# A new order of the first and last rounds, a convolution as band matrices, and a signal for every score

## The chip, the cores and the metric

One core of one Trainium2 chip runs the whole program. A time is the device time of one execution in microseconds (us). Most executions of a kernel agree within 0.3%.

## What is computed

32 sequences of 256 tokens, 128 features each, go through six residual steps.

```python
x = L0_attn_dense                                  # (32, 256, 128) f32
x = x + 0.5 * int8_ffn(layernorm(x), rhs)          # rows and columns quantised to int8, 128x128
x = x + L0_attn(layernorm(x), ...)                 # see below
x = x + 0.5 * int8_ffn(layernorm(x), rhs)
x = x + 0.5 * moe(layernorm(x), router_w, w0, w1, wo)   # top 2 of 8 experts, hidden size 688, gelu(w0 x) * (w1 x)
x = x + L1_attn(layernorm(x), wq, bq, wu, bu)      # 16 heads of 8, q = k = v, 256 x 256 scores a head
x = x + 0.5 * moe(layernorm(x), ...)                # the same mixture of experts once more

def L0_attn(dense, ...):
    # only sequence 0 of the Nystrom attention is used, by all sequences
    q, k, v = heads(dense @ qkv_w)                 # 8 heads of 64
    out = attn1 @ (pinv(attn2) @ (attn3 @ v))      # 32 landmarks; pinv: 6 Newton iterations
    out = out + conv1d(v, conv_w)                  # along the tokens, 33 taps a head, the same for its 64 features
    enc = (out @ out_w + out_b)[0] + dense
    alpha = softmax(segment_sum(adj_vals * scores[adj_rows, adj_cols], adj_rows))   # 16384 edges, 256 x 256 scores
    xl = alpha[:, None] * (dense @ wv_w + wv_b);  sw = sigmoid(-xl) ** 2
    return xl * 2 * sw + 2 * enc * (1 - sw)

# moe: logits = x @ router_w over groups of 1024 tokens; each token goes to its two best experts if they
# have room (256 places an expert), by a running count; the outputs are added with their gates.
```

## The kernel before

The 8192 tokens are 8 groups of 1024, held in SBUF as `X`. Five programs run, one for each engine: TensorE (PE), VectorE (DVE), ScalarE (ACT), GpSimd (POOL) and SyncE (SP); semaphores order them. Each engine works strictly in the order of its program.

*Phase 1* (48 to 279 us) does the first int8 FFN for each group, and beside it builds one-hot columns of the edges (`edges_*`, 16 a group). Ahead of it stand the loads: those of `flat` (L290 to L300) go out on the ACT queue, and the eight of conv_w among them are broadcast to 64 partitions each.

*The B stage* (279 to 445 us, `b_pe`, `b_act`, `b_dve`) is the Nystrom attention of sequence 0. Its pseudo-inverse (L1445 to L1470 on TensorE) is a ring: TensorE makes a product, VectorE makes `U` of it (L1704), three times an iteration, then `Z` (L1708). The convolution runs on VectorE as 132 taps on `vTp`, the values turned, each of four 128x256 tiles: 12 ahead of the loop (L1686, L1690), and five behind each of the four VectorE steps of an iteration (`taps`, L1697). The turned values are four extra matmuls (L1368) and a copy (L1512). The end of the stage is `alpha` (L1735).

*The rounds.* Then a pipeline over groups runs in rounds −2 to 10, 3 to 5 as a hardware loop. Round i does the attention (L1_attn) of group i−1, in 64 slots, then the second mixture of experts, `m1`, of group i−2, and then the first, `m0`, of group i+1; each is 24 slots, three an expert. Light work is put into the slots by `Beside`: `put((slot, f))` runs f after the heavy work of that slot. The light kinds are `e` (gated update from alpha), `q` (int8 FFN), `r0`/`r1` (routing, which ends in scatter indices `sidx`), `c0`/`c1` (combine), `a` (the attention front: normalise, turn, `afront_*`).

What the change touches in the rounds:

- `FILL = (-1, 0, 1)` (L1819): in these rounds there is no `m1`, and the light work that would stand there is put by hand by `fill` (L1890, L2013, L2128). Some of it that has no slot is kept in `left` and done bare at the next round's opening.
- `opening(R)` (L1837), rounds 1 and 2: the ten parts of an attention's first piece (`first`: eight scores, the maxima, the values) all run at slot 0, ahead of the attention. In other rounds they stand at `FIRST_SCORES` (L1817), slots 4 to 22 of the `m0` experts before it.
- `late` (L1845): in round 8 the routing `r1` of the last group is squeezed into slots 9 to 23 of the experts of group 6.
- The store of a finished group on SP (L2281 to L2286) is put at slot 0 of the attention's SP program, where it waits for that group's combine; behind it in SP's order stand the loads of the dispatched rows (`experts_open_sp`, `experts_sp`, L922).
- POOL issues scatters (`scatter_pool`, L717), gathers (`gather_pool`, L734), the gated product `e_pool` (L578) and, in round −2, the constant fills `ones_pool` (L2209 to L2214).
- `SEP = scored(4)` = 18 (L948): the first 18 of an attention's 64 scores signal `a_s1` one by one, and VectorE's row maxima (L1076, `maxima`) wait for that. The others wait for `a_slot`, the signal of the later shifted score (L1177) by which that score is done for certain.

A shifted score is a score again (L1172) less the row shift (L1177) that VectorE has made from the maxima (L1089); ScalarE takes its exponential (L1127). The front of an attention goes DVE L971 to L973, POOL L1040, SP stores to DRAM (L1020), SP loads (L1004), first score (L1154).

## Time and profile before

| | us |
|---|---|
| three runs | 2799.16, 2806.60, 2807.06; median 2806.6 |
| the profiled execution's own time | 2800.89 |
| its span | 2799.2 |
| TensorE matmul busy | 2124.0 (76%) |
| VectorE busy | 1531.5 (55%) |
| ScalarE busy | 1239.5 (44%) |
| GpSimd busy | 640.6 (23%) |
| mean granted clock of TensorE | 0.874 |

The busy share is a mean over stages with different limits, so the stretches below are read one by one. A granted clock of 1.00 is 2.4 GHz, 0.50 is 1.2 GHz. In the timelines a row is the start, the time and the line of an instruction or of a run of equal ones (x is their count), and in brackets the engine's idle time before it with what ended it.

### The profile page before, as it was taken

The numbers are of one execution on the slowest core, as the hardware profiler recorded it, in microseconds if no ns is written. First come the engines' busy times: TensorE is split into PE (matmuls) and PEld (weight loads), VectorE is DVE, ScalarE is ACT, GpSimd is POOL, SyncE is SP. The second block draws the span as 40 slices with busy tenths as digits, with TensorE's granted clock in tenths as the row PEclk, the third lists the DMA queues.
The fourth block names the chain that finished last, engine by engine and source line by source line (L and its number), as shares of the span: only waits on it lengthen the run. The fifth ranks groups of instructions, "written<-read, shape, count | busy, mean of one in ns | idle before, by whom it ended". The sixth has DMA issues, their size and how long they took to land.

```text
span 2799.2 us, 42978 instructions
## 1 busy us (share of the span) xinstructions
PE 2124.0 (76%) x13556; PEld 1584.4 (57%) x13556; DVE 1531.5 (55%) x4338; ACT 1239.5 (44%) x2623; POOL 640.6 (23%) x654
## 2 busy tenths in 40 slices
PE   2667563387777887998798789879988998868845
PEld 1455352265554655775586568647756865635634
DVE  4887484354474375557556565566474366265311
ACT  3766202353343355545554464445454444334411
POOL 2111002313022033123222322222233232112132
PEclk9876855598887989999999999999999999869967
DMA  8000000001211211311231113122222322312011
GB/s 234 3 0 0 1 0 0 22 24 44 61 43 44 66 47 50 74 53 52 54 84 50 45 51 86 53 57 57 70 52 59 84 60 55 70 37 52 28 45 38
DMA packets 228510, 140.37 MB, mean 50 GB/s; under 512 B 117073, under 2 KB 206284, under 8 KB 228306
## 3 DMA queue, kind: packets, MB, share of 16 engines
q1 hardware_dynamic: 173264, 84.55, 12.2%
q0 software_dynamic: 16928, 34.72, 4.3%
q10 hardware_dynamic: 38114, 18.53, 2.3%
q8 instruction: 109, 1.79, 0.3%
q14 instruction: 95, 0.78, 0.1%
HBM read 81.50 MB, written 57.15 MB: 50 GB/s over the span
## 4 chain that ended last, share of the span: by engine, by line
PE 46%; DVE 11%; issue 7%; ACT 6%; DMA 1%; SPq 1%; POOL 1%; another core or an unknown queue 1%; ACTq 0%; DVEq 0%; POOLq 0%
PE PS L898 14%; PE PS L866 9%; PE PS L1191 4%; PE PS L1177 4%; PE PS L1154 4%; PE PS L1172 3%; DVE AR L1076 2%; DVE xnT L1253 1%; PE PS L901 1%; ACT AR L1127 1%; PE PS L857 1%; PE PS L1139 1%; PE PS L666 1%; PE PS L876 1%; ACT AR L827 1%
## 5 line engine op out<-in xcount | busy, mean ns | idle before, releaser
L898 PE MATMUL PS<-AR,W 128*128 128x256 f32 x2560 | 639.5, 397 | 32.1 <-DVE AR L785 22.2
L785 DVE TENSOR_TENSOR AR<-AR,PS 128x512 f32<-128x512 f32 (+1 forms) x384 | 229.0, 597 | 651.9 <-ACT AR L827 514.7
L898 PEld LDWEIGHTS PS<-AR,W 128*128 128x128 f32 x2560 | 486.2, 199 | 106.2 <-DVE AR L785 18.4
L1127 ACT ACTIVATE AR<-PS 128x512 f32<-128x512 f32 x512 | 304.9, 600 | 427.8 <-PE PS L1177 380.4
L1076 DVE TENSOR_REDUCE AR<-PS 128x2 f32<-128x512 f32 x512 | 340.9, 689 | 223.7 <-PE PS L1177 118.8
L827 ACT ACTIVATE AR<-PS 128x512 f32<-128x512 f32 (+1 forms) x384 | 200.9, 524 | 529.0 <-PE PS L898 417.0
L866 PE MATMUL PS<-AR,WO 128*128 128x256 f32 (+1 forms) x1536 | 380.9, 390 | 0.0
L866 PEld LDWEIGHTS PS<-AR,WO 128*128 128x128 f32 (+1 forms) x1536 | 283.3, 191 | 78.0 <-issue 42.5
L1154 PE MATMUL PS<-AR 128*128 128x256 bf16 x1024 | 216.0, 301 | 73.9 <-DVE AR L1076 55.2
L1172 PE MATMUL PS<-AR 128*128 128x256 bf16 x1024 | 211.8, 291 | 47.7 <-ACT AR L1127 28.7
L1177 PE MATMUL PS<-AR,pick 96*128 96x256 bf16 x1024 | 210.1, 288 | 43.6 <-DVE AR L1089 41.6
L734 POOL DMA_INDIRECT AR<-YE,gidx x128 | 128.0, 1000 | 378.8 <-ACT AR L1127 342.7
L734 POOL DMA_INDIRECT AR<-YE,gidx1c x128 | 128.9, 1007 | 356.6 <-issue 247.3
L717 POOL DMA_INDIRECT XE<-xn,sidx x128 | 127.2, 994 | 332.3 <-ACT AR L1127 225.4
L1345 PE MATMUL PS<-AR 128*128 128x256 bf16 x768 | 135.1, 347 | 80.7 <-ACT AR L1604 58.0
L717 POOL DMA_INDIRECT XE<-AR,sidx x128 | 128.5, 1004 | 271.9 <-DVE AR L785 146.8
L1154 PEld LDWEIGHTS PS<-AR 128*128 128x128 bf16 x1024 | 100.1, 121 | 149.5 <-DVE AR L1076 97.3
L1191 PE MATMUL PS<-AR 128*32 128x256 f32 x2048 | 152.3, 419 | 8.3 <-ACT AR L1127 8.3
L1345 PEld LDWEIGHTS PS<-AR 128*128 128x128 bf16 x768 | 90.9, 124 | 118.7 <-ACT AR L1604 63.4
L1172 PEld LDWEIGHTS PS<-AR 128*128 128x128 bf16 x1024 | 107.0, 119 | 88.7 <-ACT AR L1127 55.4
L1177 PEld LDWEIGHTS PS<-AR,pick 96*128 96x128 bf16 x1024 | 102.3, 103 | 67.3 <-DVE AR L1089 53.5
L857 PE MATMUL PS<-ident,AR 128*128 128x128 f32 x256 | 56.4, 304 | 97.5 <-issue 46.8
(348 smaller groups left out, 2936.6 us busy)
## 6 DMA issues: line engine op xcount, KB each, us to landing
AR<-XE SPq DMA_DIRECT2D x128, 128.0 KB
YE<-AR ACTq DMA_DIRECT2D x128, 128.0 KB
AR<-QD SPq DMA_DIRECT2D x384, 32.0 KB
QD<-AR SPq DMA_DIRECT2D x8, 768.0 KB, 5.2
AR<-KD SPq DMA_DIRECT2D x64, 96.0 KB
W<-in_L_ffn_w_kernel_dram SPq DMA_DIRECT2D x2, 2560.0 KB, 13.7
OD<-AR SPq DMA_DIRECT2D x128, 36.0 KB
X<-in_L_attn_dense_dram SPq DMA_DIRECT2D x8, 512.0 KB, 4.1
```

What stands on the lines that cost most here:

```text
L717: pool.indirect_dma_start(rows_of(p, g), bass.IndirectOffsetOnAxis(ap=sidx[tab][:, k, t:t + 1], axis=0), rows[:, t, :], None, bounds_check ...
L734: pool.indirect_dma_start(yg[:, k, t, :], None, results_of(p, g), bass.IndirectOffsetOnAxis(ap=at[:, k, t:t + 1], axis=0), bounds_check=E ...
L785: ins = dve.tensor_tensor(hf[:, cols], gl[i % 2][:, cols], H[:, 2 * (i % 2) + 1, cols], ALU.mult)
L827: ins = act.activation(gl[i % 2][:, cols], H[:, 2 * (i % 2), cols], ACT.Gelu_apprx_tanh)
L866: mm = pe.matmul(Y[:, 0, 0:CAP], WO[rows, e, b, :], hid[e % 2][rows, b, :], start=(b == 0), stop=(b == HBLK - 1))
L898: mm = pe.matmul(H[:, b0, b * CAP:(b + 1) * CAP], w0[:, e, hb * P:(hb + 1) * P], xeT[e % 2], start=True, stop=True)
L1076: dve.tensor_reduce(mx[c % 2][:, :, b], score_bank(c, b).rearrange("p (h q) -> p h q", h=2), AX.X, ALU.max).then_inc(S["a_mx"], 1)
L1127: act.activation(EX[:, li, :], H[:, 2 + i % 2, :], ACT.Exp, scale=A_SCALE).then_inc(S["a_ex"], 1)
L1154: mm = pe.matmul(score_bank(c, b)[:, h * 256:(h + 1) * 256], keys(c, P, h, b), queries(c, b), start=True, stop=True)
L1172: pe.matmul(o[:, h * 256:(h + 1) * 256], keys(c, P, h, b), queries(c, b), start=(h == 0), stop=False, skip_group_check=True)
L1177: mm = pe.matmul(o.rearrange("p (h q t) -> p q h t", h=2, q=2)[:, q], pick[0:MROWS, q * PB + b:q * PB + b + 1].broadcast_to([MROWS, P]), M ...
L1191: mm = pe.matmul(Y[32 * j:32 * j + 32, 0, r * 256:(r + 1) * 256], VA[c % 2][:, 4 * r + j, h, :], EX[:, 4 * r + j, h * 256:(h + 1) * 256], ...
```

## The change

It has five parts. (1) The loads: conv_w goes once, small, into a zero-padded DRAM tensor `SD`, and from there, overlapping, into `HK`. (2) The convolution is 16 matmuls of `v0` against band matrices `ET`, added up in PSUM with the attention's output; the bands are made in the last group of phase 1 by 16 matmuls with an anti-diagonal; the taps, the turned values and their matmuls go; the loop of six iterations is written out on TensorE. (3) The first rounds: one list of light work for rounds −2 to 1; `e(1)` beside the first routing, `q(1)` at slot 0, routing `r0(1)` in slots 0 to 11 in place of 5 to 18, all else of group 3 in the ordinary round 1; the first scores of attention 0 in slots 20 to 23 of the experts of group 1; round 1 is no longer of `FILL`. POOL's fills stand ahead of `e_pool(0)`. (4) The last rounds: in round 7 the front of attention 7 stands in slots 0 to 7 of the experts of group 5 and its first scores in slots 14 to 23, the tail of attention 6 in slots 13 to 18; in round 8 the combine of group 5 stands in slots 40 to 46 of the attention, and the last routing in slots 9 to 19; in round 9 the combine of group 6 stands beside the last experts, in slots 12 to 18, and its store behind them. (5) `SEP = NS`: all 64 scores signal. Besides, the division in the attention's tail has a semaphore of its own, and TensorE waits for the residual addition at slot 10 in place of 11.

```diff
-        SEP = scored(4)
+        SEP = NS
...
-        for h in range(HEADS):
-            j, c = h % 2, h // 2
-            flat.append((cw[j * DH:(j + 1) * DH, c, :],
-                         ins["L0_attn_conv_w"].rearrange("h a k b -> h (a k b)")[h].partition_broadcast(DH)))
...
+        def bands_pe(pe):
+            pe.wait_ge(S["hk"], 16)
+            for a, heads in enumerate((range(0, 3), range(3, 6), range(6, 8))):
+                for k, h in enumerate(heads):
+                    at = k * REACH
+                    pe.matmul(CV[a][:, at:at + 2 * PAD], HK[0:2 * PAD, h, P:2 * P], anti[0:2 * PAD, P - 2 * PAD:P],
+                              start=True, stop=True)
+                    mm = pe.matmul(CV[a][:, at + 2 * PAD:at + REACH], HK[:, h, 0:P], anti, start=True, stop=True)
+                mm.then_inc(S["cv_mm"], 1)
...
+            def along(h):
+                c, j = divmod(h, 2)
+                o = Y[64 * j:64 * j + 64, c // 2, (c % 2) * SEQ:(c % 2 + 1) * SEQ]
+                pe.matmul(o, v0[:, 0, h * DH:(h + 1) * DH], ET[:, h, PAD:BAND], start=(c % 2 == 0), stop=False,
+                          skip_group_check=True)
+                pe.matmul(o[:, P - PAD:SEQ], v0[:, 1, h * DH:(h + 1) * DH], ET[:, h, 0:P + PAD], start=False,
+                          stop=False, skip_group_check=True)
...
-            with pe.Fori(0, PINV) as it:
+            for it in range(PINV):
...
                 mm.then_inc(S["pv_w"], 1)
+                if it < 4:
+                    along(2 * it)
...
                 mm.then_inc(S["pv_y"], 1)
+                if it < 4:
+                    along(2 * it + 1)
...
-                    taps(it, a)
...
-        FILL = (-1, 0, 1)
+        FILL = (-1, 0)
+        SOON_SCORES = (20, 20, 21, 21, 22, 22, 22, 23, 23, 23)
+        LAST_SCORES = range(14, 24)
...
-            return R.r is None and R.i in (1, 2)
+            return R.r is None and R.i == 2
...
-                    b.put((5, lambda: hold(dve, S["x_done"], NG + R.update("q", 2) + 1)),
-                          *zip((5, 5, 6), lr), *zip((11, 13, 14, 15, 17, 17, 18, 18), rt))
+                    b.put((0, lambda: hold(dve, S["x_done"], NG + R.update("q", 2) + 1)),
+                          *zip((0, 0, 1), lr), *zip((5, 7, 8, 8, 10, 10, 11, 11), rt))
...
+                    b.put(*zip((8, 8, 9, 9), cc), (9, lambda: hold(dve, S["x_done"], NG + R.update("c0", 0) + 1)),
+                          *zip((9, 9, 10), la), (14, lambda: afront_dve(dve, 0, Chain(dve, S["a_ch"], 0))),
+                          *zip(SOON_SCORES, first(0)))
...
+                if R.i == NG:
+                    b.put((0, lambda: gates_dve(dve, R.g(-3))),
+                          *zip((40, 42, 44, 46), combine_dve(dve, 1, R.g(-3), R.run(SUMS, "c1"))))
...
+                if turned_last(R):
+                    b.put(*zip(LAST_SCORES, attend_dve(dve, g, Chain(dve, S["a_ch"], g * A_CH + 2), None)))
...
-                    b.put(*((late(slot), f) for slot, f in r1(NEXT)))
+                    b.put(*((slot, f) for slot, (_, f) in
+                            zip((9, 9, 9, 10, 14, 15, 15, 16, 18, 18, 18, 19), r1(NEXT))))
+                if R.i == NG + 1:
+                    b.put((0, lambda: gates_dve(dve, R.g(-3))),
+                          *zip((12, 14, 16, 18), combine_dve(dve, 1, R.g(-3), R.run(SUMS, "c1"))))
...
-                    b.put((0, store))
+                    if R.i != NG + 1:
+                        b.put((NC - 1 if R.i == NG else 0, store))
...
                 experts_sp(sp, 1, n1, b, 0, w)
+                if turned_last(R):
+                    front[2]()
+                if R.i == NG + 1:
+                    store()
```

## Rows read from the trace of the kernel before

**Rows 1.** Busy time per engine by stretch (us; count behind x), granted clock, DMA share, GB/s.

```profile
445.00:548.00 103.00, 21.98 (x93) 16.91 (x94) 42.51 (x155) 36.57 (x71) 37.61 (x42) 0.50 0.04 14
548.00:652.00 104.00, 83.45 (x386) 65.78 (x386) 52.91 (x168) 49.48 (x102) 18.64 (x18) 0.89 0.10 29
652.00:759.00 107.00, 83.05 (x340) 65.05 (x340) 50.73 (x120) 46.77 (x99) 24.43 (x24) 0.86 0.23 56
759.00:780.00 21.00, 8.19 (x54) 3.35 (x54) 11.15 (x24) 2.03 (x3) 0.00 (x0) 0.56 0.02 7
...
1168.00:1248.00 80.00, 77.77 (x394) 62.88 (x393) 41.34 (x124) 34.84 (x78) 16.70 (x17) 1.00 0.33 82
...
2435.00:2473.00 38.00, 6.56 (x37) 2.19 (x37) 11.30 (x30) 2.03 (x3) 16.11 (x16) 0.53 0.33 87
...
2653.00:2697.00 44.00, 0.89 (x4) 0.25 (x3) 4.60 (x16) 0.74 (x2) 28.61 (x30) 0.53 0.22 64
```

**Rows 2.** Timeline of the loads' ACT queue: start, length, line, count.

```profile
10.64 8.36 ACTq L2422 DMA_DIRECT2D AR<-in_L_attn_conv_w_dram  x8
```

**Rows 3.** Timeline of TensorE at the start; idle before and its cause in brackets.

```profile
25.36 0.44 PE L2534 MATMUL PS<-ident,tmp 128*128 128x128 f32 x1 [25.36 <-DMA tmp<-in_L_ffn_rhs_dram]
```

**Rows 4.** Timeline of TensorE in the B stage.

```profile
295.18 1.89 PE L1368 MATMUL PS<-AR 128*128 128x256 f32 x8
```

**Rows 5.** Timeline of VectorE before the pseudo-inverse.

```profile
363.22 3.25 DVE L1690 SCALAR_TENSOR_TENSOR AR<-AR 128x256 f32<-128x256 f32 x8
```

**Rows 6.** Timeline of VectorE over one pseudo-inverse iteration.

```profile
376.21 0.42 DVE L1704 SCALAR_TENSOR_TENSOR AR<-AR,PS 128x256 f32<-128x256 f32 x1 [0.21 <-PE PS L1453]
376.55 2.06 DVE L1697 SCALAR_TENSOR_TENSOR AR<-AR 128x256 f32<-128x256 f32 x5
...
386.03 0.42 DVE L1704 SCALAR_TENSOR_TENSOR AR<-AR,PS 128x256 f32<-128x256 f32 x1 [0.21 <-PE PS L1453]
```

**Rows 7.** Timeline of TensorE in the same iteration.

```profile
376.78 1.19 PE L1458 MATMUL PS<-AR 128*128 128x128 f32 x4 [0.61 <-DVE AR L1704]
```

**Rows 8.** Timeline of TensorE ahead of the first experts.

```profile
547.90 0.66 PE L857 MATMUL PS<-ident,AR 128*128 128x128 f32 x2 [14.09 <-ACT AR L802]
```

**Rows 9.** Timeline of GpSimd ahead of the first experts.

```profile
478.19 0.94 POOL L2209 MEMSET AR<- 32x1024 f32 x1 [20.11 <-DVE AR L416]
```

**Rows 10.** Waits of TensorE, 652 to 759 us: total, times, longest.

```profile
PE PS L876 <- ACT AR L805: 11.7, 3, 8.4
```

**Rows 11.** Timeline of ScalarE in the first experts.

```profile
677.54 0.60 ACT L827 ACTIVATE AR<-PS 128x512 f32<-128x512 f32 x1 [6.78 <-remote]
```

**Rows 12.** Waits of TensorE in the attention of 1248 to 1342 us.

```profile
PE PS L1177 <- DVE AR L1089: 4.8, 5, 1.0
...
PE PS L1154 <- DVE AR L1076: 3.1, 3, 1.8
```

**Rows 13.** Timeline of TensorE inside that attention.

```profile
1289.44 0.38 PE L1177 MATMUL PS<-AR,pick 96*128 96x256 bf16 x2
1289.66 0.38 PE L1154 MATMUL PS<-AR 128*128 128x256 bf16 x2
```

**Rows 14.** Timeline of VectorE before the gap of round 7.

```profile
2418.68 1.22 DVE L971 TENSOR_TENSOR xn<-tmp,AR 128x1024 f32<-128x1024 f32 x1
```

**Rows 15.** Timeline of TensorE in the gap of round 7.

```profile
2440.32 0.62 PE L1154 MATMUL PS<-AR 128*128 128x256 bf16 x2 [4.34 <-DMA AR<-QD]
```

**Rows 16.** Waits of TensorE in the gap of round 7.

```profile
PE PS L1154 <- DVE AR L1076: 23.6, 6, 10.5
```

**Rows 17.** Timeline of VectorE before the last experts.

```profile
2647.95 0.17 DVE L651 CAST sidx<-small 128x16 int32<-128x16 f32 x1
```

**Rows 18.** Timeline of SyncE before the last experts.

```profile
2693.28 0.40 SPq L2283 DMA_DIRECT2D out_dram<-X  x1
2693.78 4.56 SPq L922 DMA_DIRECT2D AR<-XE  x3
```

**Rows 19.** Timeline of GpSimd before the last experts.

```profile
2669.89 1.04 POOL L734 DMA_INDIRECT AR<-YE,gidx1c  x1 [0.30 <-issue]
```

More of the change, by code:

```diff
@@ L32 @@
 PAD = CONV_K // 2
+BAND = SEQ + PAD
+REACH = P + 2 * PAD
 PINV = 6
-CONV0 = CONV_K - 5 * PINV
 WQK = 32
@@ L231, in build @@
         wob = ar.take((D,))
-        cw = ar.take((4, CONV_K))
+        anti = ar.take((P,))
         Wadj = ar.take((2, SEQ))
@@ L1366, in b_pe @@
             mm.then_inc(B("qk")[0], 1)
-            for c in range(4):
-                pe.matmul(PS[:, c // 2, (c % 2) * SEQ:(c % 2 + 1) * SEQ],
-                          wqkv[:, 1024 + c * P:1024 + (c + 1) * P], dT0, start=True, stop=True)
             for u in range(2):
@@ L1874, in heavy, with first, fill @@
                     b.put(*r1(R))
[L1875 to L1880 removed]
+                if R.has(-1) and R.i != NG and not opening(R):
+                    b.put(*zip(FIRST_SCORES, first(R.g(-1))))
+                return b
+            def first(n):
                 return attend_dve(dve, n, Chain(dve, S["a_ch"], n * A_CH + 2), None)
[L1883 to L1890 removed]
+            def fill(R):
                 b = Beside()
@@ L1929, in one @@
                 b = Beside()
-                if R.i in (0, 1):
-                    b.put(*((0, part) for part in left))
                 if opening(R):
-                    b.put(*((0, part) for part in first(R)))
+                    b.put(*((0, part) for part in first(n)))
                 if R.i != 0:
                     lights(R, b)
+                if R.i == -1:
+                    b.put(*zip((12, 13, 39, 46), started.pop()))
                 if R.has(0) and R.i != 0:
@@ L2046, in one @@
                 b = Beside()
+                if R.i == -1:
+                    te, ee = e_turn_act(act, 1), e_act(act, 1)
+                    b.put((9, te[0]), (9, te[1]), *((28, part) for part in ee))
                 if R.i != 0:
@@ L2086, in one @@
                           (16, lambda: act.wait_ge(S["e_fin"], ge + 1)), *zip((16, 16, 17, 17), lq_[1:]))
+                    if R.i == FIRST:
+                        b.put(*((20, part) for part in ln_act(act, L_MAIN + R.norm("e", 3), 1, xn2)))
+                if R.i == 1:
+                    experts_act(act, [(0, R.after().heavy("m0", 0), b)], R.g(1))
+                    return
                 if R.i == NG:
-                    b.put((late(4), lambda: hold(act, S["m_scatter1"], 256 * (NG - 1))))
-                    b.put(*((late(slot), f) for slot, f in r1(NEXT)))
+                    b.put((10, lambda: hold(act, S["m_scatter1"], 256 * (NG - 1))))
+                    b.put(*((slot, f) for slot, (_, f) in zip((9, 10, 10, 11, 11, 12, 13, 14), r1(NEXT))))
                 N = R.after()
@@ L2116, in heavy @@
                     b.put(*r1(R))
-                if R.has(-1) and not opening(R):
+                if R.has(-1) and R.i != NG and not opening(R):
                     if R.has(1):
@@ L2189, in one @@
                     fa = afront_pe(pe, g, u)
-                    if R.has(-1):
-                        b.put((11, lambda: pe.wait_ge(S["a_add"], 2 * n + 2)))
-                    b.put((11, tr[0]), (13, tr[1]), (15, fa[0]), (17, fa[1]))
+                    if R.has(-1) and not turned_last(R):
+                        b.put((10, lambda: pe.wait_ge(S["a_add"], 2 * n + 2)))
+                    b.put(*zip((3, 4, 5, 6) if turned_last(R) else (10, 11, 13, 14)
+                               if R.r is None and R.i == 1 else (11, 13, 15, 17), [*tr, *fa]))
+                if turned_last(R):
+                    b.put(*zip(LAST_SCORES, attend_pe(pe, g, None)))
+                if R.i == 1:
+                    experts_pe(pe, [(0, R.after().heavy("m0", 0), b)], R.g(1))
+                    return
                 if R.i == NG:
-                    b.put(*((late(slot), f) for slot, f in r1(NEXT)))
+                    b.put(*((slot, f) for slot, (_, f) in zip((12, 13, 14, 17), r1(NEXT))))
                 N = R.after()
@@ L2220, in settled @@
                     if R.has(1):
-                        d = 2 if R.i in (0, 1) else 1
-                        hold(pool, S["x_done"], NG + R.update("q", d) + 1)
+                        hold(pool, S["x_done"], NG + R.update("q", 2 if R.i == 0 else 1) + 1)
                 def beside(sem, base):
@@ L2261, in one @@
                     gather_pool(pool, 0, 0, 0, 0)
-                    e_pool(pool, 3)
-                if R.has(2) and R.i not in (0, 1):
+                if R.has(2) and R.i > 0:
                     e_pool(pool, R.g(2))
@@ L2307, in one @@
                 b = Beside()
-                if R.has(-1):
+                if R.has(-1) and not turned_last(R):
                     b.put((3, lambda: atail_sp(sp, R.g(-1))))
+                if turned_last(R):
+                    front = afront_parts(sp, R.g(0))
+                    b.put((6, front[0]), (7, front[1]), (7, lambda: atail_sp(sp, R.g(-1))))
                 experts_sp(sp, 1, n1, b, 0, w)
+                if turned_last(R):
+                    front[2]()
+                if R.i == NG + 1:
+                    store()
                 if n0 is not None:
@@ L2313, in one @@
                 b = Beside()
-                if R.has(0):
+                if R.has(0) and not turned_last(R):
                     front = afront_parts(sp, R.g(0))
```

277 lines of the change are left out of this document (124 added, 153 removed), and 4 rows, old and new, of the table B_STEPS.

## The prediction

> **What bounds the kernel now.** I read the table of busy time by stretch first, then TensorE's waits in the worst stretches, then the timelines around each of them. The page gives TensorE 76% of the span and VectorE 55%, an average over unlike stages. In the table [rows 1] the reader is to compare each stretch's length with TensorE's busy time. An ordinary expert stage, 1168 to 1248 us, is 77.8 busy of 80: nothing but less matmul work would shorten it. The stretches that are not so are where time lies: 445 to 548 (22 of 103 busy), 548 to 759 (83 of 104 and 83 of 107 for the same kind of work that takes 80 later on), 759 to 780 (8 of 21), 2435 to 2473 (7 of 38), 2653 to 2697 (1 of 44). Idle time of TensorE in these six: about 81 + 21 + 24 + 13 + 31 + 43 = 213 us. The change touches all of them. The attention stages wait a little everywhere, in short waits that come below.
>
> **The sum goes against the profiled run**, 2800.9 us (span 2799.2, 1.7 around it), 0.2% below the median 2806.6; the forecast is given against the median's level, so 5 us is added at the end.
>
> **Start.** Eight conv_w loads leave the ACT queue, 8.36 us of it [rows 2], and rhs behind them is what TensorE's first matmul waits for at 25.36 [rows 3]. The new loads of the padded kernel (SD, HK) stand on POOL's and SP's queues, behind the loads that matter, but VectorE now also waits for SD's zeros, and POOL gets three small operations. Between 8.4 gained and about half of that: **−7.5** taken, since nothing else ends so late there.
>
> **Bands in the last group of phase 1.** 16 f32 matmuls, 160 columns a head, 1280 columns; v^T's four matmuls have 1024 columns in 1.89 us [rows 4], so 2.4 us on TensorE, and three copies on ScalarE. If VectorE, the busier engine there, covers them: 0; if both lie bare, about 4. **+2.5**.
>
> **B stage.** v^T goes: −1.9 [rows 4]. The eight first taps hold VectorE 3.25 us [rows 5] and the first U stands behind them, though its matmuls end some half a microsecond into the taps: −2.7. One iteration takes 386.03 − 376.21 = 9.82 us [rows 6]. In it the five taps end at 378.61 while the matmuls that U2 needs ended at 377.97 [rows 6, 7], so VectorE answers about 0.5 late, twice: a bare iteration is about 8.7. The convolution comes back on TensorE: 400 f32 columns a head by the price of v^T are 0.74 us, double that (1.5) if TensorE stays at half clock, of which its pause for U (about 0.6) hides a part; two of them make an iteration of about 10.4. At half clock four such and two bare ones are 59.0 against 6 × 9.82 = 58.9: nothing gained. If TensorE's fuller work lifts its clock, the matmuls halve, an iteration is about 6 and six take 41: −18. I take **−10**, in between, and keep both ends. Sum of the stage: **−15** (the copy in place of the addition gives 0.6 more at most).
>
> **From alpha to the first expert.** Today the scattered rows arrive, TensorE turns their first half, and then it waits 14.09 us, up to 547.90, for ScalarE's copy L802, which is queued behind the gated update and normalisation of the next group [rows 8]. The change puts these ahead of it, so the wait goes; but their 3 to 5 us now stand in the chain before routing, and 16 memsets of 0.94 us that ran beside other work [rows 9] come ahead of POOL's first gated product, partly in the shadow of VectorE's statistics (3 to 4 us bare). −14 + 8 = **−6** (−12 to +3).
>
> **Experts of groups 0 and 1.** From 548.4 to 780, opening scores included, 231.6 us; TensorE's work in it is 83.5 + 83.1 + 8.2 = 175 us [rows 1], some of that stretched by a granted clock of 0.86 to 0.89, and about 5 us of it (gated update and int8 FFN of group 3) goes to the next round. What stalls it: results that ScalarE copies late, 11.7 us in the second stage [rows 10], two stops of 6.78 us that no engine explains ("remote") [rows 11], light work left over between the stages, and the first scores after all experts, one by one. With that work in slots and the scores in the last four slots I expect 84 + 4 + 88 + 2 = 178: **−54**. It is the largest term and the least sure. From below: the 170 us of TensorE work that remain leave no more than −62. From above: the stops stay and TensorE, which is in order, waits inside the last slots for the front's keys; then only the opening and the leftovers go, −20. I take the value near the ordinary stage's row, because the light work of a stage is now no more than an ordinary one's.
>
> **Experts of group 2** take in what was left out: **+3**. The wait for the residual addition a slot earlier: six rounds of some 0.7: **+4**.
>
> **Own signals of the scores.** VectorE's maxima now start behind their own score instead of behind a later shifted score, 2 to 3 matmul pairs of 0.22 us earlier [rows 13]. Waits that can shrink, in an attention of 94 us: 4.8 us for the shift values and 3.1 us for the maxima, both from VectorE [rows 12]. I take a quarter to a third, 2.2 us × 8 = **−18**; bounds: all of it would be −63, which the exponentials of ScalarE, in the same ring, keep from happening, so −40; on the other side the 46 further signals per attention, 368 in all, cost something. Where a signalling matmul (L1177) is followed by a score, the start to start is 0.22 us [rows 13], as with other pairs: no price is seen; 0 taken. The Trainium skill, "TensorE: Matmul & The Clock Gate", section "The cost: per-tile semaphore tail", speaks against this edit: each increment adds 26.3 ns behind a series of matmuls, and one on the last is enough. By that estimate 368 × 26.3 ns = 9.7 us would be given back if each stood on the path; the row does not show it.
>
> **Rounds 7 and 8.** The gap of 38 us [rows 1] is a chain: VectorE begins the front at 2418.68 [rows 14] (slot 19), the first score follows at 2440.32 [rows 15], 21.6 us later, then one score at a time, with VectorE held up by the combine of group 5, 23.6 us of waits [rows 16]. The change starts this front at slot 7, scores at slots 14 to 23 and puts the combine into the attention. The front's 21.6 us fit in seven slots of some 3.3 us (80 / 24 of an ordinary stage; 23 us) only just, so TensorE may stop 5 to 10 us at slot 14 or at the moved tail of attention 6 (slot 13): −38 + 8 = **−30** (−20 to −37). Attention 7 has the combine in it: **+3**.
>
> **Before the last experts.** The 44 us [rows 1] are TensorE waiting for the loads of dispatched rows, which SP issues at 2693.78, right behind the store at 2693.28 that waits for the combine [rows 18]; the combine waits for gathers that POOL issues behind the 16 scatters, from 2669.89 [rows 19]. The scatter itself was done then; it starts behind sidx at 2647.95 [rows 17], so it takes 22 us. Moving the store behind the experts takes 24 us off; routing four slots earlier 11 us more; 44 − 35 leaves 9, which I count as the landing of the loads and the rest of the scatter. **−35** (−24 to −40). The combine then ends beside the last experts, and their tail is unchanged: 0.
>
> **Sum:** −7.5 + 2.5 − 15 − 6 − 54 + 3 + 4 − 18 − 30 + 3 − 35 = −153; 2800.9 − 153 = 2648, or 2653 at the median's level. Forecast **2650**.
>
> **Rivals.** *First rounds stay long* (0.16): the stops and the in-order waits for the front's keys stay inside the stages; for it speaks that the second stage has 11.7 us behind ScalarE and the chain of 21.6 us is put into eight slots; against it that later rounds do the same without loss. −20 in place of −54, and +8 more at slot 14: about 2695. *More than forecast* (0.10): PINV at full clock (−8 more), own signals −40 (−22 more), first stages at 62 (−8 more): about 2610. *The change doesn't do it* (0.02): maxima were not what anything waited for and the longer code brings back "remote" stops, each 7 to 10 us, wherever rounds are no loop: with some twenty of them the gain is gone, about 2800. *Slower* (0.03): the signals. Each of the 368 stands on TensorE, in attention, in order; if one cost 0.41 us or more (153 / 368), the whole gain is paid back; at 0.6 us the time would be 2874. The 0.22 us of [rows 13] speak against it. *Forecast*: 0.69.
>
> **How the numbers follow.** The forecast case spans 2620 to 2680 (first stages ±15, own signals ±12, last gaps ±10, PINV ±8). The range reaches down to the better case and up to the long first rounds: **2600 to 2705**. About 0.3%, 8 us, is what a measurement can tell from no change. Faster by more: 0.95; within: 0.02; slower: 0.03.
>
> **What would show it.** Of the changed profile: TensorE's first matmul at about 17 us; iterations of 10.4 at half clock or 6 at full; no wait of L857 on L802 before the first experts; the two first expert stages of 84 to 88; attention 0 right behind them; no wait of some 10 us at L1154 in round 7; SP's loads of the last group ahead of its store, and the gap before them about 9 us; attentions of rounds 3 to 6 near 91 in place of 94. It is wrong if the sum of the first stages is above 200, if a new wait at L1154 or L1177 of 10 us or more appears inside the experts, or if attentions get longer.

## The result and the profile after

The changed kernel takes 2719.1 us (median of 8 runs, 2710.3 to 2730.6); the kernel before took 2806.8 on the same chips (8 runs). The ratio is 0.9692, 95% interval 0.967 to 0.9713: 86 us less (81 to 93). The forecast was 2650, 156 us less, with a range of 2600 to 2705. So the sign was right, and a little over half of the gain came.

The profiled execution took 2725.6 us (span 2723.8), 6 above its median, while the one of before lay 6 below its own; in the pair of traces the difference is 75.4 us. (The ten executions of the changed kernel on record fall into two groups, five of 2710 to 2717 us at a mean granted clock of 0.892 to 0.895 and five of 2722 to 2731 at 0.887 to 0.888; the profiled one is of the slower.) The table divides the 75.4 us. "The last sum for alpha" is GpSimd's second reduction over the partitions, just ahead of `alpha`; a stage begins with the first expert matmul (L898) or the first shifted score (L1172) in each trace:

| stage | before | after | difference | forecast |
|---|---|---|---|---|
| start to the last sum for alpha | 443.7 | 426.7 | −17.0 | −20 |
| from there to the first expert matmul | 104.7 | 105.7 | +1.0 | −6 |
| experts of groups 0 and 1, first scores | 232.2 | 203.4 | −28.8 | −54 |
| attention 0 | 109.5 | 109.5 | 0.0 | −2 |
| experts of group 2, first scores | 92.4 | 101.2 | +8.8 | +3 |
| attention 1 to attention 6 | 1374.6 | 1372.5 | −2.1 | −9 |
| experts of group 5 and the gap | 116.6 | 97.0 | −19.6 | −30 |
| attention 7 | 95.2 | 110.8 | +15.6 | +1 |
| experts of group 6 and the gap | 130.0 | 88.8 | −41.2 | −35 |
| experts of group 7 to the end | 100.3 | 108.2 | +7.9 | 0 |
| sum | 2799.2 | 2723.8 | −75.4 | −153 |

(Forecast: the terms of the sum, rounded, with the own signals' 18 us and the earlier wait's 4 spread over the attentions and rounds.)

The busy table of the changed kernel, stretches that answer to those of [rows 1], and some more (columns as there: PE, PEld, DVE, ACT, POOL busy, granted clock, DMA share, GB/s):

```profile
428.00:532.00 104.00, 23.93 (x109) 18.37 (x110) 52.43 (x189) 34.07 (x70) 38.17 (x42) 0.50 0.04 13
532.00:628.00 96.00, 81.31 (x370) 64.52 (x370) 44.69 (x135) 46.10 (x98) 19.91 (x18) 0.91 0.10 32
628.00:726.00 98.00, 72.29 (x324) 56.40 (x323) 33.61 (x78) 30.00 (x66) 22.10 (x22) 0.90 0.25 60
726.00:736.00 10.00, 9.07 (x36) 6.60 (x36) 1.06 (x3) 2.62 (x7) 0.00 (x0) 0.83 0.08 26
...
1133.00:1209.00 76.00, 73.77 (x377) 59.90 (x377) 37.47 (x114) 33.35 (x74) 16.17 (x16) 1.00 0.29 76
...
2319.00:2416.00 97.00, 79.70 (x371) 63.76 (x370) 39.27 (x68) 30.17 (x70) 6.05 (x6) 0.89 0.28 63
2416.00:2526.00 110.00, 84.50 (x769) 55.03 (x767) 59.84 (x165) 49.55 (x96) 31.78 (x32) 0.83 0.17 46
2600.00:2615.00 15.00, 6.53 (x20) 4.10 (x19) 0.45 (x3) 1.78 (x5) 7.77 (x8) 0.73 0.23 73
2615.00:2690.00 75.00, 68.32 (x297) 55.14 (x298) 22.34 (x50) 22.07 (x54) 16.00 (x16) 0.92 0.16 45
```

Read it as before: length against TensorE's busy time. The opening of 21 us is gone (726 to 736 is now busy), and the gap of 38 us has become part of a stage of 97 with 79.7 busy. Before the last experts, from the last matmul L898 of group 6 to the first of group 7, 52.4 us are down to 18.4, most of them in the stretch from 2600 to 2615. But attention 7 (2416 to 2526) has 110 us where it had 95, and the two first expert stages, 96 and 98, are still far from the 76 of an ordinary one.

What was forecast and came, on TensorE's timeline: the first matmul at 14.95 in place of 25.36 [rows 3]:

```profile
14.95 0.45 PE L2558 MATMUL PS<-ident,tmp 128*128 128x128 f32 x1 [14.95 <-DMA tmp<-in_L_ffn_rhs_dram]
```

and the pseudo-inverse, on VectorE and on TensorE. One iteration lasts 375.76 − 369.40 = 6.36 us where it lasted 9.82 [rows 6], at a granted clock of 1.00, with the convolution (L1466, L1468) in TensorE's pauses:

```profile
369.40 0.42 DVE L1711 SCALAR_TENSOR_TENSOR AR<-AR,PS 128x256 f32<-128x256 f32 x1 [1.27 <-PE PS L1479]
...
375.76 0.42 DVE L1711 SCALAR_TENSOR_TENSOR AR<-AR,PS 128x256 f32<-128x256 f32 x1 [1.27 <-PE PS L1479]
```

```profile
369.97 0.68 PE L1484 MATMUL PS<-AR 128*128 128x128 f32 x4 [0.61 <-DVE AR L1711]
370.58 0.65 PE L1466 MATMUL PS<-AR 128*64 128x256 f32 x2
371.06 0.41 PE L1468 MATMUL PS<-AR 128*64 128x144 f32 x2
371.40 0.71 PE L1490 MATMUL PS<-AR 128*128 128x128 f32 x4
```

What came otherwise. On TensorE's timeline of the last group of phase 1, the band matmuls (L1341, L1343) hold up the last part of the FFN's matmuls (L460) from 253.86 to 261.60, 7.7 us:

```profile
253.86 0.63 PE L1341 MATMUL PS<-AR 32*128 32x32 f32 x2
...
261.60 0.63 PE L460 MATMUL PS<-qrhs,xnT 128*128 128x128 bf16 x4
```

and, on GpSimd's timeline behind alpha, the first gated product (L578) starts at 451.35; its operands were there at 438.6. The 16 fills end at 443.8, and then the profile shows 7.54 us without a cause:

```profile
427.82 0.94 POOL L2204 MEMSET AR<- 32x1024 f32 x1 [0.72 <-DVE nalpha L1738]
...
442.86 0.95 POOL L2205 MEMSET AR<- 64x1024 f32 x1
451.35 2.47 POOL L578 TENSOR_TENSOR AR<-AR,xg 128x512 f32<-128x512 f32 x2 [7.54 <-issue]
```

In the attention that stood in [rows 12], TensorE's waits have hardly changed, 4.8 and 3.1 have become 4.0 and 2.7, and that for ScalarE has gone from 4.6 to 5.1:

```profile
PE PS L1172 <- ACT AR L1127: 5.1, 6, 2.1
PE PS L1177 <- DVE AR L1089: 4.0, 5, 1.2
PE PS L1154 <- DVE AR L1076: 2.7, 3, 1.7
```

And there are stops that the profile puts to "remote" or "issue", that is, to nothing that it can name. These are ScalarE's in the first experts and in attention 0 (before, attention 0 had 10.65 and 3.61 us of them), and VectorE's and TensorE's in attention 7 (new):

```profile
651.16 0.60 ACT L827 ACTIVATE AR<-PS 128x512 f32<-128x512 f32 x1 [11.26 <-remote]
...
817.30 0.60 ACT L1127 ACTIVATE AR<-PS 128x512 f32<-128x512 f32 x1 [7.27 <-remote]
...
828.87 1.09 ACT L1127 ACTIVATE AR<-PS 128x512 f32<-128x512 f32 x2 [10.70 <-remote]
```

```profile
2431.24 0.69 DVE L1076 TENSOR_REDUCE AR<-PS 128x2 f32<-128x512 f32 x1 [6.50 <-remote]
...
2442.65 1.29 DVE L1076 TENSOR_REDUCE AR<-PS 128x2 f32<-128x512 f32 x2 [5.78 <-remote]
```

```profile
2435.45 1.11 PE L378 MATMUL PS<-ident,xn 128*128 128x128 f32 x4 [6.90 <-issue]
```

ScalarE's stops of this kind above 3 us, in the unrolled rounds and beside transfers, add up to 31 us before (6.78, 6.78, 10.65, 3.61, 3.08) and to 58 after (4.00, 11.26, 7.27, 10.70, 7.04, 3.10, 6.60, 7.74; without one of 11.56 at 510.16 that ends with a result of VectorE). In the trace each of these lies in a stretch where GpSimd issues indirect transfers back to back, 1.3 us apart.

In the stage that ends with round 7 TensorE stands where the forecast had it stand, at the scores and at the tail, 13 us in place of the 8 that it gave them: the front's keys, the tail of attention 6, a score:

```profile
PE PS L1154 <- DMA AR<-QD: 5.0, 1, 5.0
PE PS L1280 <- DVE tmp L1255: 4.9, 1, 4.9
PE PS L1154 <- DVE AR L1076: 3.4, 1, 3.4
```

### The profile page after: what moved, and what is told of

It is laid out like the page before. It is cut to its first block, busy times and chain, and to the rows that moved or that the text cites. A ratio compares the mean times of both kernels' runs of the same rounds, so it can differ in the third digit from the quotient of the medians.

```text
span 2723.8 us, 42689 instructions
## 1 busy us (share of the span) xinstructions
PE 2133.6 (78%) x13612; PEld 1586.0 (58%) x13612; DVE 1474.9 (54%) x4206; ACT 1231.8 (45%) x2621; POOL 645.3 (24%) x656
## 4 chain that ended last, share of the span: by engine, by line
PE 52%; DVE 17%; issue 14%; ACT 9%; DMA 2%; POOL 2%; another core or an unknown queue 2%; SPq 2%; DVEq 0%; ACTq 0%; POOLq 0%
PE PS L898 14%; PE PS L866 9%; PE PS L1191 5%; PE PS L1177 4%; PE PS L1154 4%; PE PS L1172 3%; PE PS L1366 2%; DVE small L327 2%; DVE AR L1076 2%; ACT AR L1127 2%; ACT AR L827 1%; DVE xnT L1253 1%; PE PS L901 1%; PE PS L857 1%
## 5 line engine op out<-in xcount | busy, mean ns | idle before, releaser
L898 PE MATMUL PS<-AR,W 128*128 128x256 f32 x2560 | 634.5, 394 | 21.8 <-DVE AR L785 18.6
L785 DVE TENSOR_TENSOR AR<-AR,PS 128x512 f32<-128x512 f32 (+1 forms) x384 | 228.6, 597 | 660.4 <-ACT AR L827 498.7
L898 PEld LDWEIGHTS PS<-AR,W 128*128 128x128 f32 x2560 | 482.5, 198 | 92.1 <-DVE AR L785 14.8
L1127 ACT ACTIVATE AR<-PS 128x512 f32<-128x512 f32 x512 | 304.0, 599 | 380.9 <-PE PS L1177 330.7
L1172 PE MATMUL PS<-AR 128*128 128x256 bf16 x1024 | 215.9, 295 | 52.1 <-ACT AR L1127 46.6
L1177 PE MATMUL PS<-AR,pick 96*128 96x256 bf16 x1024 | 215.0, 293 | 28.5 <-DVE AR L1089 27.0
L1172 PEld LDWEIGHTS PS<-AR 128*128 128x128 bf16 x1024 | 107.8, 119 | 95.6 <-ACT AR L1127 73.4
L1177 PEld LDWEIGHTS PS<-AR,pick 96*128 96x128 bf16 x1024 | 104.5, 105 | 53.5 <-DVE AR L1089 37.6
L1631 ACT ACTIVATE AR<-AR 128x256 bf16<-128x256 bf16 x256 | 107.9, 496 | 26.3 <-DVE AR L1620 18.9
```

Source lines behind the costliest of these rows:

```text
L785: ins = dve.tensor_tensor(hf[:, cols], gl[i % 2][:, cols], H[:, 2 * (i % 2) + 1, cols], ALU.mult)
L898: mm = pe.matmul(H[:, b0, b * CAP:(b + 1) * CAP], w0[:, e, hb * P:(hb + 1) * P], xeT[e % 2], start=True, stop=True)
L1127: act.activation(EX[:, li, :], H[:, 2 + i % 2, :], ACT.Exp, scale=A_SCALE).then_inc(S["a_ex"], 1)
L1172: pe.matmul(o[:, h * 256:(h + 1) * 256], keys(c, P, h, b), queries(c, b), start=(h == 0), stop=False, skip_group_check=True)
L1177: mm = pe.matmul(o.rearrange("p (h q t) -> p q h t", h=2, q=2)[:, q], pick[0:MROWS, q * PB + b:q * PB + b + 1].broadcast_to([MROWS, P]), M ...
```

## The experiments

**One: does the early signal of each score matter?** All as changed, but

```diff
-        SEP = NS
+        SEP = scored(4)
```

> The changed kernel with SEP = scored(4) as before, so that only the first 18 of an attention's 64 scores signal; all else is as changed. Theory A (the forecast's step): own signals take about 2.2 us off each attention, so without them the time is 2719 + 18 = 2737 us, and the attentions of rounds 3 to 5 get longer than 94 us. Theory B: each attention is a ring that passes through ScalarE's exponential, and a maximum that comes earlier only moves TensorE's wait to that, so the time stays within 5 us of 2719, TensorE's total wait at L1154 and L1177 for VectorE rises and its wait at L1172 for ScalarE falls by as much.

2726.7 us, ratio 0.9711 (0.9689 to 0.9734) against 0.9692 (0.967 to 0.9713) with own signals: 5 us, and the intervals overlap. The attentions of rounds 3 to 6 took 89.0, 92.6, 92.0 and 88.5 us against 91.2, 94.0, 94.9 and 87.0 with own signals, and all eight add up to 757.6 against 756.7. Not 18 us: theory B on the time. The waits did move as the forecast had it. In these four attentions TensorE's wait for the shift values (L1177 for L1089) is 3.3 us each with own signals and 5.1 without, and that for ScalarE (L1172 for L1127) 5.2 and 4.8. So the wait shrank and the attention did not; of theory B's second half, that the wait moves to ScalarE, the traces show 0.4 us of the 1.8.

**Two: are the stops made by GpSimd's runs of indirect transfers?** The loop rounds spread these over the slots of the work beside them (`pace`); the unrolled rounds did not. Now they do:

```diff
-                    "c1": free if n0 is None else beside("m_hid", lambda q: HP * n0 + 5 + q),
+                    "c1": (beside("m_hid", lambda q: HP * n0 + 5 + q) if n0 is not None else
+                           beside("a_ex", lambda q: NS * n + 2 + 2 * q) if R.i == NG else
+                           beside("m_hid", lambda q: HP * n1 + 5 * q // 8) if R.i == NG + 1 else free),
...
-                    "s0": free if n1 is None else beside("m_hid", lambda q: HP * n1 + 7 * q // 8),
+                    "s0": (beside("m_hid", lambda q: HP * n1 + 7 * q // 8) if n1 is not None else
+                           beside("m_hid", lambda q: HP * n0 + 11 + 5 * q // 8) if R.i == 0 else
+                           beside("a_ex", lambda q: NS * n + 30 + 7 * q // 4) if R.i == 1 else free),
...
-                    gather_pool(pool, 0, 0, 0, 0)
+                    gather_pool(pool, 0, 0, 0, 0, beside("m_hid", lambda q: HP * (n0 + 1) + q // 2))
```

> The changed kernel with the runs of 16 indirect transfers that GpSimd issues back to back in the unrolled rounds spread over slots of the heavy work beside them, as the loop rounds do: scatter of group 1 beside the experts of group 0, gather of group 0 beside the experts of group 1, scatter of group 2 in attention 0, gather of group 5 in attention 7, gather of group 6 beside the last experts. Theory A: the stops of 6 to 12 us of ScalarE, VectorE and TensorE that the profile puts to 'remote' or 'issue' (at 651, 817, 829, 2434 to 2442 and 2640 us, some 45 us) come from such runs meeting code that an engine executes for the first time; spread, they go, and the time falls by 30 to 45 us to about 2680. Theory B: the stops belong to the unrolled code alone; they stay, and the time is 2719 or up to 10 us more.

2702.0 us, ratio 0.9615 (0.9591 to 0.9639): 22 us less than the changed kernel, below the 30 to 45 of theory A, above theory B. The busy table of this run, attention 7 and the last experts:

```profile
2406.00:2506.00 100.00, 78.35 (x773) 52.10 (x773) 59.59 (x165) 50.15 (x99) 32.26 (x32) 0.91 0.19 51
2598.00:2668.00 70.00, 66.43 (x300) 53.35 (x299) 22.33 (x50) 22.07 (x54) 15.99 (x16) 0.98 0.18 49
```

Attention 7 went from 106.7 us (first to last shifted score) to 95.4, the last experts from 68.6 to 62.7. The other stops stayed where the spreading did not take. The indices of group 2's scatter are ready so late that 13 of its 16 transfers still ran back to back, and ScalarE stopped for 7.0 and 7.3 us there. The gathers of groups 0 and 6 still have 14 and 10 transfers in a row, with stops of ScalarE of 7.9 and 7.6 us. The scatter of group 7, left as it was, still stops ScalarE for 9.5. So the 11 us of attention 7, where the spreading took, are the clearest part. (The two programs are the same up to alpha, where this trace is 9.6 us ahead, 7.4 of it in the B stage, as the next section has it; the 22 us do not rest on the difference of the traces' spans.)

**Three: the same the other way round.** In the loop rounds, one of the two spread runs is set free:

```diff
-                    "s1": free if n is None else beside("a_ex", lambda q: NS * n + 30 + 7 * q // 4),
+                    "s1": free if n is None or R.r is not None else beside("a_ex", lambda q: NS * n + 30 + 7 * q // 4),
```

> The changed kernel with one of the spread runs of GpSimd, the 16 scatters for the second experts beside the attention of loop rounds 3 to 5 (spread from slot 30 on, about 2.5 us apart), issued back to back instead. Theory A: a run of indirect transfers 1.3 us apart is by itself what stops ScalarE and VectorE, in any code; each of the three attentions then shows stops of 5 to 12 us under 'remote' or 'issue', and the time rises by 15 to 40 us. Theory B: it takes such a run and code that is executed for the first time; rounds 4 and 5, and most of 3, show no stop, and the time stays within 5 us of 2719.

2765.2 us, ratio 0.9824 (0.9805 to 0.9843): 37 us more, theory A. The trace is of the fastest of its runs (2743.6). In it the three attentions took 103.4, 100.9 and 99.8 us in place of 91.2, 94.0 and 94.9, with stops in each, in the second and third turn of the loop as in the first. So such a run is enough by itself, without code that runs for the first time. Nor is it the loading of code: the trace lists the DMA packets that load instructions, and of the changed kernel's 14 stops of 4 us and more beside such runs 12 have no such packet in them; in the other two the last one ends 1.9 us or more before the stop does. GpSimd's run, and beside it TensorE and ScalarE, on the timelines of the first of these attentions:

```profile
1244.11 1.03 POOL L717 DMA_INDIRECT XE<-xn,sidx  x1 [0.30 <-issue]
1245.45 1.01 POOL L717 DMA_INDIRECT XE<-xn,sidx  x1 [0.31 <-issue]
...
1263.51 0.98 POOL L717 DMA_INDIRECT XE<-xn,sidx  x1 [0.30 <-issue]
```

```profile
1249.54 0.38 PE L1177 MATMUL PS<-AR,pick 96*128 96x256 bf16 x2
...
1259.34 0.62 PE L1172 MATMUL PS<-AR 128*128 128x256 bf16 x2 [7.00 <-issue]
```

```profile
1248.64 0.60 ACT L1127 ACTIVATE AR<-PS 128x512 f32<-128x512 f32 x1 [2.10 <-PE PS L1177]
1258.69 0.60 ACT L1127 ACTIVATE AR<-PS 128x512 f32<-128x512 f32 x1 [9.45 <-remote]
```

TensorE ends a shifted score (L1177) at 1249.92 and bumps the semaphore that ScalarE's exponential (L1127) waits for. ScalarE starts it at 1258.69. It ends at 1259.29, and TensorE, which waits for that, starts the next at 1259.34: ScalarE's own signal arrives at once. The trace's records of semaphore updates say the same for all. Matching each instruction with the first update of its semaphore behind its end, where five or more transfers were issued in the 8 us before, 25 of 42 of TensorE's signals in this run are recorded 1.5 to 9.2 us after the end of their matmul, elsewhere 5 of 1821. Of ScalarE's and VectorE's in such stretches, 80, none is over 0.02 us late. Ends of matmuls are modelled, so whether the signal or the matmul itself is late the trace can't tell; how the transfers bring it about is not shown either.

**Four: the fills on GpSimd.**

```diff
+                    e_pool(pool, 0)
+                    pool.wait_ge(S["e_enc"], 1)
                     operands()
-                    e_pool(pool, 0)
                     rest()
```

> The changed kernel with GpSimd's 16 fills behind its first gated product in place of ahead of it. Theory A: the fills (end at 443.8) and the stop of 7.5 us behind them hold the product from 438.6 to 451.35 us, 12.8 us on the chain from alpha to the first expert; moved, the first expert starts 12 to 13 us earlier and the time is about 2706 us. Theory B: the stop of 7.5 us is not the fills' and stays, so 5 us are gained, about 2714.

2714.2 us, ratio 0.966 (0.9636 to 0.9684): some 9 us less, though the intervals overlap. By the time alone this could be theory B. The trace has theory A's mechanism: the stop of 7.5 us is gone, the product stands right behind its operands again (GpSimd's timeline; the last sum for alpha was at 426.1, nearly as in the changed kernel), and the first expert matmul comes 95.0 us behind that sum in place of 105.7:

```profile
437.98 2.49 POOL L578 TENSOR_TENSOR AR<-AR,xg 128x512 f32<-128x512 f32 x2 [11.52 <-PE PS L548]
```

**Five: the band matmuls behind the FFN's.**

```diff
-                if isinstance(g, int) and g == NG - 1:
-                    bands_pe(pe)
                 qq[2]()
+                if isinstance(g, int) and g == NG - 1:
+                    bands_pe(pe)
```

> The changed kernel with the 16 band matmuls behind the last part of the int8 FFN's matmuls of the last group in place of ahead of it. Theory A: 7.7 us of TensorE stand ahead of the FFN result on which VectorE's next steps wait, and make the last group of phase 1 9.6 us longer than before; behind it they lie beside VectorE's work and the time falls by 5 to 8 us, to about 2712. Theory B: the one-hot columns are late anyway and TensorE is what bounds the last group; no change.

2722.1 us, ratio 0.9694 (0.967 to 0.9718): no change to be measured. In the trace the last group is 28.8 us in place of 36.1, as theory A has it, and so it is in all three later kernels with this order (28.7 to 28.9). The time does not confirm it; 7 us are about what one such interval leaves open, so what the order is worth in all stays open.

**Six: the convolution's part alone, on the kernel before.** The edit is the change's own lines for loads, bands, taps and the loop of the pseudo-inverse, nothing else.

> The kernel before with the convolution part of the change alone (loads, band matrices, taps and turned values taken out, loop of the pseudo-inverse written out). By the changed profile: start 9 us earlier, last group of phase 1 some 7 to 9 us longer, pseudo-inverse at 6.35 us an iteration for the four that carry the convolution (TensorE at its full clock) in place of 9.82, B stage 18 us shorter in all: about -17, 2790 us. The forecast's step had iterations of 10.4 us or, as its better end, 6; the sum of its terms was -20.

2777.0 us, ratio 0.9859 (0.9837 to 0.9881): 40 us less than before, 33 to 46, more than any sum of mine. Its trace has the expected 17 us up to alpha; but it is that of its slowest run (2793.4; the other three 2770.7 to 2781.4), so where the rest lies is not shown. Up to 7 us of it can be the B stage, which has two lengths (next section) and here the longer. By this, and if the parts add up, about 46 of the changed kernel's 86 us are the rounds'; the pair of traces gives them 58.

**Seven: the store alone, on the kernel before.**

```diff
-                    b.put((0, store))
+                    if R.i != NG + 1:
+                        b.put((0, store))
...
                 experts_sp(sp, 1, n1, b, 0, w)
+                if R.i == NG + 1:
+                    store()
```

> The kernel before with one edit: in round 9 SyncE issues the store of group 6 behind the loads of the last experts instead of ahead of them. Theory A (the forecast's step): the store is what holds the loads from 2670 to 2694 us, so the gap of 44 us before the last experts falls by 24 and the time to about 2783. Theory B: the loads start 24 us earlier, but VectorE's program has the combine of group 6, which ends at 2693, ahead of the last experts' products, so TensorE gets a few matmuls further and then waits for VectorE (at L876 or L898); the time falls by no more than 5 us.

2802.2 us, ratio 0.9959 (0.9941 to 0.9978): 11 us less. TensorE starts the last group 24 us sooner behind the experts of group 6 (28.4 us in place of 52.4), and then waits 14.7 us for VectorE, whose program has the last combine (L754) ahead of the experts' products (L785). Timelines of TensorE and VectorE:

```profile
2680.70 0.66 PE L857 MATMUL PS<-ident,AR 128*128 128x128 f32 x2 [18.95 <-issue]
...
2701.68 2.07 PE L898 MATMUL PS<-AR,W 128*128 128x256 f32 x4 [14.74 <-DVE AR L785]
```

```profile
2699.66 1.14 DVE L754 SCALAR_TENSOR_TENSOR X<-AR,small,X 128x128 f32<-128x128 f32 x4 [4.10 <-DMA AR<-YE,gidx1c]
2700.94 0.69 DVE L785 TENSOR_TENSOR AR<-AR,PS 128x512 f32<-128x512 f32 x1
```

Theory B, though with a larger remainder than the 5 us it allowed: with the combine where it was, most of the store's 24 us are lost again, so they need the combine's move into the experts' slots as well.

**Eight: the edits together** (spread runs, those beside attention 0 from slot 42 with `5 * q // 4` and beside the last experts with `3 * q // 4`; fills and bands moved).

> The changed kernel with the three edits of the runs before together: GpSimd's runs spread (those beside attention 0 and beside the last experts wider than before), its fills behind the first gated product, the band matmuls behind the FFN's. By the parts: -22, -9 and -5 add up to about 2685 us if they are independent; the stop in attention 0 should be shorter than in the run where the spread was from slot 30.

2675.7 us, ratio 0.951 (0.9492 to 0.9528): 51 us less than the changed kernel and below both kernels. Attention 0 took 96.9 us in place of 105.4, attention 7 93.0 in place of 106.7, the last experts 60.2 in place of 68.6. ScalarE still stops for 7.9, 6.2 and 9.5 us, each beside a run that is left dense (group 0's gather, half of group 2's scatter, group 7's scatter).

**Nine: own signals once more, without the stops.** The kernel of eight with `SEP = scored(4)`.

> The kernel of the run 'best' with SEP = scored(4), as before the change. With the stops of GpSimd's runs largely gone, what own signals are worth shows better. Theory A: they are worth the 18 us that the forecast gave them, hidden before by the scatter of the runs: about 2694 us. Theory B: they are worth 0 to 6 us, because VectorE's maxima are not what the attentions wait for: 2676 to 2682 us.

2672.3 us, ratio 0.9516 (0.9494 to 0.9537) against 0.951: nothing. The eight attentions add up to 734.0 us without own signals and to 739.6 with them.

**Ten: less work for the maxima.** The kernel of eight, with half of each maximum left out:

```diff
-                dve.tensor_reduce(mx[c % 2][:, :, b], score_bank(c, b).rearrange("p (h q) -> p h q", h=2), AX.X,
-                                  ALU.max).then_inc(S["a_mx"], 1)
+                dve.tensor_reduce(mx[c % 2][:, :, b], score_bank(c, b).rearrange("p (h q) -> p h q", h=2)[:, :, 0:128],
+                                  AX.X, ALU.max).then_inc(S["a_mx"], 1)
```

> The kernel of the run 'best' with each row maximum of the attention (L1076, 512 per program, 0.69 us each) taken over the first half of the keys' columns only. It leaves out that half of the maxima; the softmax divides by its own sum, so a smaller shift changes it little. Some 0.25 us less of VectorE per slot. Theory A: VectorE's maxima and the shift values made from them set the pace of the attentions, so each of eight gets 5 us or more shorter: 2635 us or less. Theory B: TensorE's own work and ScalarE's exponentials set it; the time stays within 10 us of 2676.

2634.7 us, ratio 0.9384 (0.937 to 0.9399): 35 us less. The eight attentions add up to 699.9 us in place of 739.6, 5 us each on average (9 in attention 0, nothing in attention 7), theory A. So VectorE's work on the maxima does set the pace, and not the moment at which it learns of a score. Whether by its load, or because the shift values come sooner, this run does not separate. The time from a score's end to the start of its maximum fits: over the 64 pairs of each of the three loop attentions its median is 0.84 us before the change and 0.61 to 0.78 after, 0.75 to 0.85 in run eight and 0.75 to 0.91 in nine, while the longest stay at 4 to 5 us with own signals and without.

## Why the forecast was wrong, by its own steps

The terms that failed most are the first experts (25 us short), the own signals (18 us for nothing) and attention 7 (15 us over). One of the forecast's own signs of being wrong came: the first stages add up to 203.4 us, over its 200.

- **Start, −7.5**: −10.4 at the first matmul, −9.3 at the first of phase 1's landmark matmuls (L484), so the sign and the cause held and the size was some 2 us low.
- **Bands, +2.5**: the last group took 36.1 us in place of 26.5, +9.6. The bound of 4 took TensorE's time for the columns alone and counted VectorE as the cover; but the matmuls stood in TensorE's order ahead of what VectorE waits for. The step failed by a queue that I did not walk, and by its price: these 16 small matmuls, at a granted clock of 0.72 in that stretch, take 7.7 us where the columns alone were priced at 2.4.
- **B stage, −15**: −18.6 from its first matmul to the last sum for alpha (163.1 us before, 144.5 after). With −9.3 at the start, +1.2 in the middle groups of phase 1 and +9.6 in its last group this makes the −17.0 of the table. The iterations are at the better end, 6.36 us: TensorE's fuller work went with a granted clock of 1.00 in four iterations and 0.71 and 0.50 in the two after them. I took a value between two ends that exclude each other. And 144.5 us is the longer of two lengths: four traces with this convolution have it, and in the six others (runs one, two, three, five, nine, ten) the clock is still 1.00 in the last two iterations and the stage takes 137.0 to 139.3. So the step's gain was 18.6 us here and 24 to 26 elsewhere, against −15. That the three terms up to alpha add up to −17.0, near the −20 of the forecast, is luck: each was off, and the errors cancel.
- **Alpha to the first expert, −6**: +1.0. The wait of 14.1 us went, as said. The fills cost 12.8 us on the chain and not 3 to 4: 5.2 as work, and 7.5 that GpSimd stood behind them. Run four gives 10.7 of it back in its trace.
- **First experts, −54**: −28.8. The order did what it should, but the stops that I counted as going (6.78 us, [rows 11]) are not of the order. They belong to GpSimd's runs, and these are in the new order, too: 11.3 us at 651, 4.0 and 2.2 near 600. TensorE waits 6.7 us at L876 behind ScalarE's longest stop, 8.5 us in four waits at L857 for ScalarE's copies (L809; one of the four, 2.2, beside a stop), 6.5 us for the front's keys and 7.3 us at the first scores (4.2, 1.6 and 1.5): 29 us where the forecast had left 8. The rival "first rounds stay long" had the outcome in part, with the wrong cause; the rival that did name the stops had twenty of them and 0.02.
- **Own signals, −18**: 0 within 5 us (runs one and nine). The step took the releaser of a wait for its price. The wait for the shift values did shrink, by 1.8 us an attention, and the attention stayed as long, which fits VectorE still having the same work to do (run ten). By the rule of the Trainium skill ("TensorE: Matmul & The Clock Gate", "The cost: per-tile semaphore tail"), 26.3 ns for each further increment, the estimate was 9.7 us given back. The traces show no such price in TensorE's stream: in the three loop attentions the second matmul of a score and the next matmul start 0.11 us apart (median) with the signal and without it.
- **Rounds 7 and 8, −30 and +3**: −19.6 and +15.6. The first is the forecast's own mechanism with 5 us more at the same three waits, and a stage that is TensorE's for 79.7 of 97 us. The second failed for the same reason as the first experts: the gather of group 5 and the scatter of group 6 run beside attention 7, the first without pace, as it was before in the gap; run two takes 11.3 us off by spreading it.
- **Before the last experts, −35**: −41.2, right in the mechanism and just past the better end of its range (−40), with the combine's move, not by the store alone (run seven).
- **Tail, 0**: +7.9, the stop of 7.7 us beside the last gather; gone in run eight.

The 78 us that are missing between the traces, by stages: 25 in the first experts, 15 in attention 7 and 8 at the end, of which stops hold about 9, 11 and 8; 10 in the stage of round 7, its three waits; 9 in attentions 0 to 6, where the own signals should have shown; 7 behind alpha, the fills; 6 in the experts of group 2, which I have not taken apart. The start and its B stage lack 3, and the last experts gave 6 more than forecast. What stays open: 23 us more that run six shows by time than its trace has up to alpha (7 of them may be the B stage's two lengths), what sets which of these lengths an execution takes, and whether moving the bands is worth its 7 us.

## What to carry to other kernels

A stop that a profile gives no engine for is a row like any other: look up what runs beside it in every place where it stands, before counting it as gone. If a loop paces its transfers and the unrolled rounds at its ends do not, the difference is a cost. Do not price an earlier signal by the wait that ends with it, but by the work that the released engine still has in front of it.

## What the runs showed of the hardware

Indirect transfers that GpSimd issues 1.3 us apart, 16 in a row, go with signals of TensorE that are recorded up to 9 us late, in loops and outside. Where a run was spread over 31 us or more (most of the loop rounds' runs, attention 7's gather in run eight; 2 to 4 us apart on average, with a few at 1.3) no stop beside it was above 4 us (one of 4.7 in run ten); each longer one that is left in run eight has transfers 1.3 us apart beside it. The reverse does not hold: ten transfers 1.3 us apart beside the last experts of run eight (from 2585) went with no stop of this kind above 1.1 us. ScalarE's and VectorE's signals are not late.

And the pseudo-inverse: with the convolution's matmuls in TensorE's pauses, and without the taps on VectorE, an iteration took 6.36 us in place of 9.82, at a granted clock of 1.00 (2.4 GHz) in place of 0.50. That these matmuls raised the clock is what fits; no run here varied them alone. The fifth iteration, without them, took 7.7 us at 0.71 in four traces and 5.88 us at 1.00 in the six others, with the same matmuls ahead of it. VectorE's rows of that iteration, in the changed kernel and in run one:

```profile
388.46 0.42 DVE L1711 SCALAR_TENSOR_TENSOR AR<-AR,PS 128x256 f32<-128x256 f32 x1 [1.27 <-PE PS L1479]
...
396.15 0.42 DVE L1711 SCALAR_TENSOR_TENSOR AR<-AR,PS 128x256 f32<-128x256 f32 x1 [2.19 <-PE PS L1479]
```

```profile
389.02 0.42 DVE L1711 SCALAR_TENSOR_TENSOR AR<-AR,PS 128x256 f32<-128x256 f32 x1 [1.27 <-PE PS L1479]
...
394.90 0.42 DVE L1711 SCALAR_TENSOR_TENSOR AR<-AR,PS 128x256 f32<-128x256 f32 x1 [1.27 <-PE PS L1479]
```
